# A transformer block with windowed attention and eight experts: new orders ahead of the mix, and another second norm at the end

## The chip, the cores and the metric

The kernel runs on the 8 cores of one Trainium2 chip. Each core computes 256 of the 2048 tokens and talks to no other core. The metric is the device time in microseconds (us) of the slowest core. Before the change the median of three runs is 46.33 us (46.25 to 46.45).

The text uses these names: TensorE (PE, its weight loads PEld), VectorE (DVE), ScalarE (ACT), GpSimd (POOL), SyncE (SP).

## The reference, cut to what matters

```python
xn = layernorm(x)                                   # no weights
# attention block on xn
h  = ln(xn, ln1_g, ln1_b)
q, k, v = split(h @ qkv_w + qkv_b)                  # 16 heads of 8
scores  = [q . shift(k, d) for d in 0..32, 48, 64, 96, 128, 192] * scale + pos_bias, masked
alpha   = softmax(scores)
flat    = sum_d alpha_d * shift(v, d)
gate    = sigmoid(h @ gate_w + gate_b)
x1      = xn + (flat * gate) @ out_w + out_b
ffn     = gelu(ln(x1, ln2_g, ln2_b) @ fc1_w + fc1_b) @ fc2_w + fc2_b
# eight experts on xn, the two best of a router
gu      = xn @ gate_up_proj[e] + gate_up_bias[e]    # halves: gate, up
act_e   = (clip(up, -7, 7) + 1) * g * sigmoid(1.702 g),  g = min(gate, 7)
moe     = sum_e w_e * (act_e @ down_proj[e] + down_bias[e])
out     = x + (x1 + ffn) + moe
```

## The kernel before, in words

A core holds its 256 tokens as two tiles of 128. Every instruction stream is written out by hand: each engine has one list of instructions, run in that order, and semaphores tie the lists together. There are no loops over data beyond the two tiles, the eight experts and the four 512-column banks of near scores; order in the file is order on the engine.

The work around the change, in stages:

- **Near attention (0 to 32 back).** Scores of eight blocks lie in four PSUM banks. VectorE takes their maxima (`near_max`) and transposes their exponentials (`near_transpose(0..3)`, L573), ScalarE forms the exponentials (`near_weights`, `last_weights`), TensorE multiplies them with the values (`near_values(0..3)`, L874). GpSimd masks the maxima (L322) and TensorE turns them by token (`maxima_to_tokens`, L861).
- **Far attention (48, 64, 96, 128, 192 back).** GpSimd multiplies q with the five shifted keys, a tile at a time (`far_scores(0)`, `far_scores(1)`, L298); VectorE sums (`far_score_sum`, L631), takes the maximum (L637), joins it with the near one (L642) and forms exponents (L643, L645, semaphore `expo_sh`). ScalarE takes exp (L455, L456). The products with the values (`far_values`) are shared: VectorE does three offsets of tile 0 and five of tile 1 (L650), GpSimd two of tile 0 (L304).
- **Sum and mix.** VectorE scales the near part (L659), sums tile 1's far part by a reduction (L663), TensorE sums tile 0's far part with an identity (`far_sum`, L845), VectorE adds both (L666, L669), takes the reciprocal (L672) and normalizes into `o` (L675). TensorE transposes `o` (L912), VectorE forms `mix_t` (L682).
- **Experts.** `experts_in(e)` on TensorE (L823) fills a bank; ScalarE writes the up half with its bias (`up_out`, L424) and the activated gate half `th` (`glu_out`, L418). The up half is clipped, on GpSimd for e < POOL_CLIPS = 2 (L330), else on VectorE (`clip(e)`, L578). VectorE multiplies (`times_gate(e)`, L588), GpSimd multiplies by the router's weight (`times_weight(e)`, L312), and TensorE adds `experts_out(e)` (L836) to a sum bank.
- **End.** TensorE forms attention's output (L920), VectorE x1 (L690) and its statistics (L694, L697), ScalarE the root (L465, between two table loads that stand behind L462 and L467), VectorE the reciprocal (L702) and the normalized `z2` (L706). TensorE transposes z2 into two banks (L929), VectorE and ScalarE copy one each with ln2's weights (L710, L469). Then fc1 (L937), Gelu (L473), the last `experts_out`, fc2 (L946), the final additions on VectorE (L717, L722), and two stores.

The semaphore that closes the expert sum (`outs_ps`) and fc2 stand on one queue: TensorE issues `experts_out(7)` ahead of fc2, so fc2 can't start before GpSimd has finished `times_weight(7)`.

Of the kernel before, what the change touches and what calls it, by code (L numbers as in the profile page):

```python
# [19 lines left out]
HN = HD + 1  # L20
# [14 lines left out]
POOL_CLIPS = 2  # L35
# [27 lines left out]
def build(nc, x_own, x_halo, xt, first_consts, w_first, w_gate, late_consts, router, gate_up, down, down_bias, fc1, fc2, out_w, out, w_rows):  # L63
# [3 lines left out]
    with ExitStack() as ctx:  # L67
        def sb(name, shape, dt=fp32):
            return ctx.enter_context(nc.sbuf_tensor(name, shape, dt))
# [32 lines left out]

        stats = sb("stats", [128, TILES, 6])
# [24 lines left out]
        prod = sb("prod", [128, OWN_TILES, NFAR, HEADS, HD + 1])  # L128
        heads_prod = prod[:, :, :, :, 0:HD]
# [5 lines left out]
        ofar = sb("ofar", [128, HEADS, HN])  # L135
        o_sum = sb("o_sum", [128, OWN_TILES, HEADS, HN])
# [25 lines left out]
        def bank(b, c0=0, c1=512):  # L162
            return ps[:, 512 * b + c0:512 * b + c1]
# [5 lines left out]
        B_OT, B_ATTN, B_Z2, B_FC1, B_FC2 = 5, 4, (3, 5), (2, 6, 4, 0), (1, 3)  # L169
# [4 lines left out]
        FAR_SUM = bank(B_NTOK, 64, 64 + HEADS * HN)  # L174
# [6 lines left out]
                 "near_exp nmask_done probt_done v_ps v_done far_ps far_ev far_shift far_bias far_prod sfar_sum sfar_done ntok_ps expo_sh expo_done "  # L181
                 "far_exp far_pv far_pv_pool ofar_done far_sum_ps near_part o_add linv_done o_ps o_done o_tr mix_done attn_ps x1_read stats2 sd2_done rs2_done z2_done z2_tr h2_a "
                 "h2_b fc1_ps hid_done fc2_ps outs_ps sum_done y_done w_tr wt_done w_stored wrep_in0 wrep_in1 gu_ps u_done th_done "
# [3 lines left out]
        with nc.Block() as block:  # L187
# [44 lines left out]
            def _(pool):  # L232
# [58 lines left out]
                P.tensor_scalar(prod[:, :, :, :, HD], cl[:, C_FAR:C_OBR].rearrange(  # L291
                    "p (t f h) -> p t f h", t=OWN_TILES, f=NFAR), 1.0, 0.0, ALU.mult, ALU.add).then_inc(S["far_bias"], 1)

                def far_scores(t):
                    pool.wait_ge(S["qtok_done"], 1)
                    pool.wait_ge(S["far_ev"], 2)
                    pool.wait_ge(S["far_shift"], 16 * 2 * len(SHIFTS))
                    P.tensor_tensor(heads_prod[:, t], q_tok[:, t, :].rearrange("p (h d) -> p h d", d=HD).unsqueeze(  # L298
                        1).to_broadcast([128, NFAR, HEADS, HD]), kvf[:, 4 * t + 2:4 * t + 2 + NFAR, 0, :].rearrange(
                            "p f (h d) -> p f h d", d=HD), ALU.mult).then_inc(S["far_prod"], 1)  # L300

                def far_values():
                    pool.wait_ge(S["far_exp"], 1)
                    P.tensor_tensor(heads_prod[:, 0, 3:5],  # L304
                                    prod[:, 0, 3:5, :, HD].unsqueeze(3).to_broadcast([128, 2, HEADS, HD]),
                                    kvf[:, 5:7, 1, :].rearrange("p f (h d) -> p f h d", d=HD), ALU.mult
                                    ).then_inc(S["far_pv_pool"], 1)
# [12 lines left out]

                pool.wait_ge(S["near_max"], SC_BANKS)
# [16 lines left out]
            def _(act):  # L338
                A = nc.scalar

                def col(c):
                    return cb[:, c:c + 1]
# [112 lines left out]
                A.activation(prod[:, :, :, :, HD], expo[:, :, 0:NFAR, :], ACT.Exp).then_inc(S["far_exp"], 1)  # L455
# [3 lines left out]
                for e in range(3, EXPERTS):  # L459
# [19 lines left out]
            def _(dve):  # L479
# [8 lines left out]
                def col(c):  # L488
                    return cb[:, c:c + 1]
# [138 lines left out]
                def far_score_sum(t):  # L628
                    dve.wait_ge(S["far_bias"], 1)
                    dve.wait_ge(S["far_prod"], t + 1)  # L630
                    V.tensor_reduce(sfar[:, t], prod[:, t], AX.X, ALU.add).then_inc(S["sfar_sum"], 1)  # L631

                far_score_sum(0)
                near_transpose(3)
# [11 lines left out]
                clip(2)  # L646
                dve.wait_ge(S["far_exp"], 1)

                def far_values(t, n):
# [9 lines left out]
                V.tensor_tensor(o_sum[:], O_NEAR.rearrange("p t (h n) -> p t h n", n=HN),  # L659
                                expo[:, :, NFAR, :].unsqueeze(3).to_broadcast([128, OWN_TILES, HEADS, HN]), ALU.mult  # L660
                                ).then_inc(S["near_part"], 1)
                dve.wait_ge(S["far_pv"], 2)
                V.tensor_reduce(ofar[:], prod[:, 1].rearrange("p f h n -> p h n f"), AX.X, ALU.add).then_inc(S["ofar_done"], 1)  # L663
                dve.wait_ge(S["near_part"], 1)
                dve.wait_ge(S["far_sum_ps"], 1)
                V.tensor_tensor(o_sum[:, 0], o_sum[:, 0], FAR_SUM.rearrange("p (h n) -> p h n", n=HN), ALU.add  # L666
                                ).then_inc(S["o_add"], 1)
                dve.wait_ge(S["ofar_done"], 1)
                V.tensor_tensor(o_sum[:, 1], o_sum[:, 1], ofar[:], ALU.add).then_inc(S["o_add"], 1)  # L669
                clip(3)  # L670
                dve.wait_ge(S["o_add"], 2)
                V.reciprocal(linv[:], o_sum[:, :, :, HD]).then_inc(S["linv_done"], 1)  # L672
                dve.wait_ge(S["linv_done"], 1)
                for t in (1, 0):
                    V.tensor_tensor(o[:, t, :].rearrange("p (h d) -> p h d", d=HD), o_sum[:, t, :, 0:HD],  # L675
                                    linv[:, t, :].unsqueeze(2).to_broadcast([128, HEADS, HD]), ALU.mult
                                    ).then_inc(S["o_done"], 1)
# [26 lines left out]
                dve.wait_ge(S["rs2_done"], 1)  # L704
                for t in range(OWN_TILES):
                    V.tensor_scalar(z2[:, t, :], x1[:, t, :], mv[:, t, 0:1], rs[:, 0, t:t + 1], ALU.subtract, ALU.mult  # L706
                                    ).then_inc(S["z2_done"], 1)
                times_gate(6)
                dve.wait_ge(S["z2_tr"], 1)
                V.tensor_scalar(h2_t[:, 0:128], bank(B_Z2[0], 0, 128), col(C_G2), col(C_B2), ALU.mult, ALU.add  # L710
                                ).then_inc(S["h2_a"], 1)
# [14 lines left out]
            def _(pe):  # L726
# [112 lines left out]
                def far_sum():  # L839

                    pe.wait_ge(S["expo_sh"], 1)
                    pe.wait_ge(S["far_pv"], 1)
                    pe.wait_ge(S["far_pv_pool"], 1)
                    for f in range(NFAR):
                        last = E.matmul(FAR_SUM, ident, prod[:, 0, f].rearrange("p h n -> p (h n)"), start=(f == 0),  # L845
                                        stop=(f == NFAR - 1), skip_group_check=True)
                    last.then_inc(S["far_sum_ps"], 1)

# [68 lines left out]
                pe.wait_ge(S["u_done"], 5)  # L917
                pe.wait_ge(S["th_done"], 5)
# [5 lines left out]
                for e in range(5):  # L924
                    experts_out(e)

                pe.wait_ge(S["z2_done"], OWN_TILES)
                for t in range(OWN_TILES):
                    E.transpose(bank(B_Z2[t], 0, 128), z2[:, t, :], ident).then_inc(S["z2_tr"], 1)  # L929
                experts_out(5)  # L930
                pe.wait_ge(S["h2_a"], 1)
                pe.wait_ge(S["h2_b"], 1)
# [6 lines left out]
                for e in range(6, EXPERTS):  # L939
                    last = experts_out(e)  # L940
# [90 lines left out]
```

## Time and profile before

| | |
|---|---|
| median of 3 runs | 46.33 us (46.25 to 46.45) |
| the profiled execution | 46.09 us, span of its slowest core 44.2 us |
| the cores' spans | 43.7 to 44.2 us, granted clock 0.996 to 1.0 |
| busy, share of the span | TensorE 83%, VectorE 74%, ScalarE 64%, GpSimd 52% |

The profile's page gives shares over the whole span. The chain of waits follows the work that ended last back through the engines, and the timeline lists instructions by start; a row that ends in "x2" holds two instructions in a row of one line, with their total time. A time that stands in front of a row counts from the start of the span of the core in question, core 4 where nothing else is said.

### The profile page before, as it was taken

Reading aid. Unit: us, or ns where it says so; the run is one execution under the profiler, and the core shown is the slowest. Engines: PE = TensorE matmul, PEld = TensorE weight load, DVE = VectorE, ACT = ScalarE, POOL = GpSimd, SP = SyncE. Lnnn points to the kernel's source line nnn. Section 1 sums busy time; section 2 is a strip of 40 time slices with the busy share of each in tenths; the row PEclk is TensorE's granted clock in tenths of the full one; section 3 lists DMA queues with packets and bytes.
Section 4 is the critical chain, followed back from the end, with each engine's and each line's share of the span. In section 5 each row is a group of like instructions: output and inputs, shape, how many; then the busy total and the mean of one; then the engine's idle time right before and its main releaser. Section 6 shows DMA issues by size and latency. Waiting matters only on the chain.

```text
span 44.2 us, 1055 instructions; the slowest of 8 cores (43.7 to 44.2 us)
## 1 busy us (share of the span) xinstructions
PE 36.7 (83%) x370; PEld 26.3 (60%) x370; DVE 32.5 (74%) x88; ACT 28.4 (64%) x67; POOL 23.0 (52%) x43
## 2 busy tenths in 40 slices
PE   0999589999996999499999959979988828999800
PEld 0323046788884868099698449837953224889600
DVE  2003995799979799999689699999999998304310
ACT  0940339799599579999930999993991864690000
POOL 5700429975008899899997440007799266500000
PEclk9999999999999999999999999999999999999999
DMA  0399279898829996698314995740000000000021
GB/s 0 55 331 242 52 214 242 161 188 239 348 101 209 260 250 117 145 278 209 125 51 159 282 297 161 104 145 30 9 0 0 0 0 0 7 15 0 0 70 49
DMA packets 3622, 5.69 MB, mean 129 GB/s; under 512 B 528, under 2 KB 2592, under 8 KB 3616
## 3 DMA queue, kind: packets, MB, share of 16 engines
q1 hardware_dynamic: 3328, 5.42, 48.4%
q10 hardware_dynamic: 288, 0.20, 1.5%
q8 instruction: 3, 0.05, 0.7%
q14 instruction: 3, 0.02, 0.3%
HBM read 4.55 MB, written 0.14 MB: 106 GB/s over the span
## 4 chain that ended last, share of the span: by engine, by line
DVE 40%; PE 21%; ACT 14%; issue 8%; DMA 7%; POOL 4%; POOLq 0%; DVEq 0%
DMA xo<-in_x_own 7%; PE ps L937 4%; PE ps L946 4%; ACT vbd L432 4%; ACT prob L411 4%; DVE th L588 3%; DVE prod L650 3%; PE ps L836 3%; DVE kvf L551 2%; ACT prob L402 2%; DVE kbd L545 2%; PE ps L744 2%; DVE z L706 2%; DVE sfar L631 2%; PE ps L823 2%
## 5 line engine op out<-in xcount | busy, mean ns | idle before, releaser
L312 POOL TENSOR_TENSOR act_w<-th,w_rep 128x256 f32<-128x256 f32 x8 | 6.2, 786 | 6.6 <-DVE th L588 6.6
L823 PE MATMUL ps<-xn_t,gu 128*128 128x256 f32 x32 | 8.0, 389 | 0.0
L823 PEld LDWEIGHTS ps<-xn_t,gu 128*128 128x128 f32 x32 | 5.7, 189 | 0.7
L731 PE MATMUL ps<-warm 128*128 128x512 bf16 x12 | 4.5, 536 | 1.2 <-DVE warm L491 1.2
L836 PE MATMUL ps<-act_w,down_sb 128*128 128x256 f32 x16 | 4.7, 399 | 0.3 <-POOL act_w L312 0.2
L787 PE MATMUL ps<-kbd,qm 128*128 128x256 f32 x16 | 3.9, 388 | 0.4 <-ACT ps L357 0.4
L588 DVE SCALAR_TENSOR_TENSOR th<-th,up 128x256 f32<-128x256 f32 x8 | 4.1, 546 | 0.1
L424 ACT ACTIVATE up<-ps,up_bias 128x256 f32<-128x256 f32 x8 | 3.7, 482 | 0.8 <-PE ps L823 0.8
L418 ACT ACTIVATE th<-ps,wa 128x256 f32<-128x256 f32 x8 | 3.7, 494 | 0.0
L836 PEld LDWEIGHTS ps<-act_w,down_sb 128*128 128x128 f32 x16 | 2.7, 189 | 1.7 <-POOL act_w L312 1.5
L731 PEld LDWEIGHTS ps<-warm 128*128 128x128 bf16 x12 | 1.5, 132 | 3.4 <-issue 1.6
L787 PEld LDWEIGHTS ps<-kbd,qm 128*128 128x128 f32 x16 | 2.9, 189 | 1.0 <-ACT qm L386 0.6
L298 POOL TENSOR_TENSOR prod<-q_tok,kvf 128x640 f32<-128x640 f32 x2 | 3.1, 1550 | 0.2 <-DMA kvf<-kvf 0.2
L573 DVE STREAM_TRANSPOSE prob_t<-prob 128x512 f32<-128x512 f32 x4 | 2.8, 694 | 0.4 <-ACT prob L411 0.4
L874 PE MATMUL ps<-vbd,prob_t 128*32 128x36 f32 x128 | 2.3, 200 | 0.7 <-ACT vbd L432 0.7
L874 PEld LDWEIGHTS ps<-vbd,prob_t 128*32 128x32 f32 x128 | 2.0, 112 | 1.3 <-ACT vbd L432 1.0
L562 DVE TENSOR_REDUCE nmax<-ps 128x8 f32<-128x512 f32 x4 | 2.7, 669 | 0.0
L503 DVE BATCH_NORM_STATS2 stats<-xo 128x6 f32<-128x128 f32 x2 | 0.5, 286 | 2.9 <-DMA xo<-in_x_own 2.9
L402 ACT ACTIVATE prob<-prob 128x512 f32<-128x512 f32 x3 | 1.9, 631 | 0.8 <-DVE prob L567 0.7
L473 ACT ACTIVATE hid<-ps,wa 128x256 f32<-128x256 f32 x4 | 1.8, 473 | 0.8 <-PE ps L937 0.8
L357 ACT COPY ps<-ca 128x512 f32<-128x512 f32 x4 | 2.2, 594 | 0.0
L330 POOL TENSOR_SCALAR up<-up 128x256 f32<-128x256 f32 x2 | 2.1, 1066 | 0.2
(137 smaller groups left out, 84.3 us busy)
## 6 DMA issues: line engine op xcount, KB each, us to landing
gu<-in_gate_up SPq DMA_DIRECT2D x2, 512.0 KB, 9.0
w_rep<-w_rows SPq DMA_DIRECT2D x2, 512.0 KB, 5.9
kvf<-kvf SPq DMA_DIRECT2D x3, 192.0 KB, 3.0
down_sb<-in_down SPq DMA_DIRECT2D x1, 512.0 KB, 7.0
fc_sb<-in_fc SPq DMA_DIRECT2D x2, 256.0 KB, 6.6
ca<-in_first_consts SPq DMA_DIRECT2D x1, 256.0 KB, 6.0
wa<-in_w_first SPq DMA_DIRECT2D x1, 211.0 KB, 3.5
cl<-in_late_consts SPq DMA_DIRECT2D x1, 196.0 KB, 6.9
```

Source lines behind the costliest of these rows:

```text
L298: P.tensor_tensor(heads_prod[:, t], q_tok[:, t, :].rearrange("p (h d) -> p h d", d=HD).unsqueeze(1).to_broadcast([128, NFAR, HEADS, HD]), ...
L312: P.tensor_tensor(act_w[:, e, :], th[:, e, :], w_rep[:, e, :], ALU.mult).then_inc(S["act_done"], 1)
L402: A.activation(prob[:, b, :], prob[:, b, :], ACT.Exp).then_inc(S["near_exp"], 1)
L418: A.activation(th[:, e, :], bank(B_GU[e % len(B_GU)], 0, OWN), ACT.Gelu_apprx_sigmoid, bias=col(C_GU + 2 * e)).then_inc(S["th_done"], 1)
L424: A.activation(up[:, e, :], bank(B_GU[e % len(B_GU)], OWN, 2 * OWN), ACT.Identity, bias=up_bias[:, e:e + 1]).then_inc(S["u_done"], 1)
L573: V.transpose(prob_t[:, SC_BLOCKS * b:SC_BLOCKS * b + SC_BLOCKS].rearrange("p s g w -> p (s g w)"), prob[:, b, :]).then_inc(S["probt_done" ...
L588: V.scalar_tensor_tensor(out=th[:, e, :], in0=th[:, e, :], scalar=TOP, in1=up[:, e, :], op0=ALU.min, op1=ALU.mult).then_inc(S["gu_act"], 1)
L731: last = E.matmul(bank(b), warm[:, 0:128], warm[:], start=True, stop=True, skip_group_check=True)
L787: last = E.matmul(sc[b][:, i].rearrange("p g w -> p (g w)"), qm[:, s].rearrange("p j r -> p (j r)"), kbd[:, :, BLOCK * s:BLOCK * s + WINDO ...
L823: last = E.matmul(bank(B_GU[e % len(B_GU)], OWN * half, OWN * half + OWN), gu[:, e, INNER * half:INNER * half + INNER], xn_t[:], start=Tru ...
L836: return E.matmul(bank(B_ACC, 0, OWN), down_sb[:, e, :], act_w[:, e, :], start=False, stop=(e == EXPERTS - 1), skip_group_check=True)
L874: last = E.matmul(O_NEAR[32 * g:32 * g + 32, t, VB * hg:VB * hg + VB], prob_t[:, s, hg, BLOCK * half:BLOCK * half + BLOCK], vbd[:, s + hal ...
```

## The change

On VectorE, `near_transpose(3)` moves behind the far exponents; one of the ten far score products comes from GpSimd to VectorE; the far products are shared the other way round (GpSimd four offsets of tile 0; VectorE five of tile 1 and one of tile 0); the reduction, the identity sum on TensorE and two additions give way to three additions over `prod`, which has a sixth slot for the near part. `clip(3)` and `clip(2)` go to GpSimd (POOL_CLIPS = 4). On TensorE `experts_in(1)` comes ahead of the near values and `near_values(3)` behind `experts_in(4)`. At the end, x1 comes right behind `times_gate(2)`; z2 is formed on ScalarE ahead of the Gelu table, from a scale and a shift; both transposes go to one bank and one VectorE copy; gates 3 and 4 stand between the shift and that copy, clips and gates 5 to 7 behind it.

The diff, shortened; lines in plain words stand for code that is told above.

```diff
-POOL_CLIPS = 2
+POOL_CLIPS = 4
-        prod = sb("prod", [128, OWN_TILES, NFAR, HEADS, HD + 1])
+        prod = sb("prod", [128, OWN_TILES, NFAR + 1, HEADS, HN])
...
@@ gpsimd
                 far_scores(0)
+                far_scores(1)        # now NFAR - t offsets: five of tile 0, four of tile 1
                 pool.wait_ge(S["near_max"], SC_BANKS)
                 P.tensor_tensor(nmax_m...
-                far_scores(1)
-                for e in range(POOL_CLIPS):
-                    clip e
-                pool.wait_ge(S["sfar_done"], 1)
-                far_values()                       # offsets 3, 4 of tile 0
+                clip(0)
+                far_values(0, 1)                   # offsets 1 to 4 of tile 0
+                for e in range(1, POOL_CLIPS):
+                    clip(e)
                 for e in range(EXPERTS):
                     times_weight(e)
@@ scalar
                 A.activation(sd[:, 0, 0:OWN_TILES], mv[:, 0:OWN_TILES, 1], ACT.Sqrt, bias=EPS
                              ).then_inc(S["sd2_done"], 1)
+                act.wait_ge(S["x1_read"], 1)
+                act.wait_ge(S["rs2_done"], 2)
+                for t in range(OWN_TILES):
+                    A.activation(z2[:, t, :], x1[:, t, :], ACT.Identity, bias=z2_shift[:, t:t + 1], scale=rs[:, 0, t:t + 1]
+                                 ).then_inc(S["z2_done"], 1)
                 A.activation(scratch[:, 2:3], warm[:, 0:1], ACT.Gelu)
-                act.wait_ge(S["z2_tr"], 2)
-                A.activation(h2_t[:, 128:], bank(B_Z2[1], 0, 128), ACT.Identity, bias=col(C_B2), scale=col(C_G2)
-                             ).then_inc(S["h2_b"], 1)
@@ vector
                 far_score_sum(0)
-                near_transpose(3)
+                V.tensor_tensor(heads_prod[:, 1, NFAR - 1], q_tok[:, 1, :]..., kvf[:, 5 + NFAR, 0, :]..., ALU.mult
+                                ).then_inc(S["last_prod"], 1)
+                dve.wait_ge(S["last_prod"], 1)
                 far_score_sum(1)
...
-                clip(2)
+                near_transpose(3)
                 dve.wait_ge(S["far_exp"], 1)
-                far_values(0, 3)
                 far_values(1, NFAR)
+                far_values(0, 1)
                 dve.wait_ge(S["expo_done"], 1)
                 dve.wait_ge(S["o_ps"], 1)
-                V.tensor_tensor(o_sum[:], O_NEAR..., ALU.mult).then_inc(S["near_part"], 1)
-                V.tensor_reduce(ofar[:], prod[:, 1]..., AX.X, ALU.add)
-                V.tensor_tensor(o_sum[:, 0], o_sum[:, 0], FAR_SUM..., ALU.add)
-                V.tensor_tensor(o_sum[:, 1], o_sum[:, 1], ofar[:], ALU.add)
-                clip(3)
-                V.reciprocal(linv[:], o_sum[:, :, :, HD])
+                V.tensor_tensor(prod[:, :, NFAR], O_NEAR..., ALU.mult).then_inc(S["near_part"], 1)
+                dve.wait_ge(S["near_part"], 1)
+                dve.wait_ge(S["far_pv"], OWN_TILES)
+                dve.wait_ge(S["far_pv_pool"], 1)
+                V.tensor_tensor(prod[:, :, 0:3], prod[:, :, 0:3], prod[:, :, 3:6], ALU.add).then_inc(S["o_add"], 1)
+                for i in (1, 2):
+                    dve.wait_ge(S["o_add"], i)
+                    V.tensor_tensor(prod[:, :, 0], prod[:, :, 0], prod[:, :, i], ALU.add).then_inc(S["o_add"], 1)
+                dve.wait_ge(S["o_add"], 3)
+                V.reciprocal(linv[:], prod[:, :, 0, :, HD])
...
                 mix_t
-                clip(4)
                 times_gate(2)
-                times_gate(3)
-                times_gate(4)
                 x1, statistics
-                clip(5)
-                clip(6)
+                clip(4)
                 dve.wait_ge(S["sd2_done"], 1)
                 V.reciprocal(rs[:, 0, 0:OWN_TILES], sd[:, 0, 0:OWN_TILES]).then_inc(S["rs2_done"], 1)
+                dve.wait_ge(S["rs2_done"], 1)
+                V.scalar_tensor_tensor(out=z2_shift[:], in0=mv[:, 0:OWN_TILES, 0], scalar=-1.0, in1=rs[:, 0, 0:OWN_TILES],
+                                       op0=ALU.mult, op1=ALU.mult).then_inc(S["rs2_done"], 1)
+                times_gate(3)
+                times_gate(4)
+                dve.wait_ge(S["z2_tr"], 1)
+                V.tensor_scalar(h2_t[:], bank(B_Z2, 0, OWN), col(C_G2), col(C_B2), ALU.mult, ALU.add
+                                ).then_inc(S["h2_done"], 1)
+                clip(5)
                 times_gate(5)
-                z2[:, 0, :], z2[:, 1, :] (V.tensor_scalar, subtract and multiply)
+                clip(6)
                 times_gate(6)
-                V.tensor_scalar(h2_t[:, 0:128], bank(B_Z2[0], 0, 128), ...)
                 clip(7)
                 times_gate(7)
@@ tensor
                 weights_to_rows()
+                experts_in(1)
                 near_values(0)
                 near_values(1)
-                experts_in(1)
                 experts_in(2)
                 near_values(2)
-                near_values(3)
                 maxima_to_tokens()
                 experts_in(3)
                 experts_in(4)
+                near_values(3)
                 open_sum()
-                far_sum()
...
                 experts_in(7)
                 attention's output, waits for u_done 5 and th_done 5 moved behind it
-                experts_out(0) to (4), z2 transposes (banks 3 and 5), experts_out(5), fc1, experts_out(6), (7), fc2
+                experts_out(0) to (2), z2 transposes (both bank 3), experts_out(3), fc1, experts_out(4) to (7), fc2
```

## Rows read from the trace of the kernel before

**Rows 1.** The chain that ended last: share of the span by engine.

```profile
DVE 40%; PE 21%; ACT 14%; issue 8%; DMA 7%; POOL 4%; POOLq 0%; DVEq 0%
```

**Rows 2.** The same chain's last pieces: start, us, what.

```profile
39.20 0.86 PE ps L836 x4
40.06 1.80 PE ps L946 x16
...
41.88 0.29 DVE y_t L722
```

**Rows 3.** Timeline, VectorE ahead of the mix: start, us, engine, line, operation [idle before].

```profile
22.25 0.90 DVE L631 TENSOR_REDUCE sfar<-prod 128x80 f32<-128x720 f32 x1
...
23.65 0.19 DVE L642 TENSOR_TENSOR nall<-ps,nfar 128x32 f32<-128x32 f32 x1
...
24.86 0.56 DVE L650 TENSOR_TENSOR prod<-prod,kvf 128x384 f32<-128x384 f32 x1 [0.35 <-ACT prod L455]
...
24.86 1.77 DVE L650 TENSOR_TENSOR prod<-prod,kvf 128x384 f32<-128x384 f32 x2 [0.35 <-ACT prod L455]
...
26.55 0.44 DVE L659 TENSOR_TENSOR o_sum<-ps,expo 128x288 f32<-128x288 f32 x1
...
28.86 0.35 DVE L672 RECIPROCAL linv<-o_sum 128x32 f32<-128x32 f32 x1
...
29.24 0.49 DVE L675 TENSOR_TENSOR o<-o_sum,linv 128x128 f32<-128x128 f32 x2
```

**Rows 4.** Timeline, GpSimd from 18 us on.

```profile
18.31 1.56 POOL L298 TENSOR_TENSOR prod<-q_tok,kvf 128x640 f32<-128x640 f32 x1 [0.20 <-DMA kvf<-kvf]
...
24.97 0.98 POOL L304 TENSOR_TENSOR prod<-prod,kvf 128x256 f32<-128x256 f32 x1 [0.93 <-ACT prod L455]
...
32.09 0.84 POOL L312 TENSOR_TENSOR act_w<-th,w_rep 128x256 f32<-128x256 f32 x1 [0.36 <-DVE th L588]
...
36.55 0.72 POOL L312 TENSOR_TENSOR act_w<-th,w_rep 128x256 f32<-128x256 f32 x1 [0.49 <-DVE th L588]
...
38.04 0.73 POOL L312 TENSOR_TENSOR act_w<-th,w_rep 128x256 f32<-128x256 f32 x1 [0.76 <-DVE th L588]
```

**Rows 5.** Timeline of core 0: GpSimd's clips, and VectorE beside them.

```profile
21.52 2.21 POOL L330 TENSOR_SCALAR up<-up 128x256 f32<-128x256 f32 x2 [0.22 <-ACT up L424]
...
23.45 0.33 DVE L643 TENSOR_TENSOR expo<-sfar,nall 128x160 f32<-128x160 f32 x1
```

**Rows 6.** Timeline, VectorE behind the mix.

```profile
32.26 0.94 DVE L588 SCALAR_TENSOR_TENSOR th<-th,up 128x256 f32<-128x256 f32 x1
...
33.13 0.41 DVE L690 TENSOR_TENSOR x<-ps,xn_b 128x256 f32<-128x256 f32 x1
...
34.82 0.40 DVE L588 SCALAR_TENSOR_TENSOR th<-th,up 128x256 f32<-128x256 f32 x1
...
36.89 0.53 DVE L578 TENSOR_SCALAR up<-up 128x256 f32<-128x256 f32 x1
...
37.53 0.43 DVE L588 SCALAR_TENSOR_TENSOR th<-th,up 128x256 f32<-128x256 f32 x1
```

**Rows 7.** Timeline, ScalarE.

```profile
12.38 1.14 ACT L386 ACTIVATE qm<-ps,q_bias,q_scale 128x128 f32<-128x128 f32 x3
...
31.41 0.47 ACT L418 ACTIVATE th<-ps,wa 128x256 f32<-128x256 f32 x1
...
31.89 1.28 ACT L462 ACT_TABLE_LOAD   x1
...
34.38 0.20 ACT L465 ACTIVATE sd<-mv 128x2 f32<-128x2 f32 x1 [0.99 <-DVE mv L697]
```

**Rows 8.** Timeline, TensorE, and a VectorE copy of 256 columns.

```profile
7.24 0.54 DVE L532 TENSOR_SCALAR h_t<-ps,wa 128x256 f32<-128x256 f32 x1 [0.49 <-PE ps L744]
...
30.86 0.71 PE L920 MATMUL ps<-outw,mix_t 128*128 128x128 f32 x4
...
36.20 0.44 PE L929 MATMUL ps<-xo,z 128*128 128x128 f32 x2 [0.97 <-DVE z L706]
```

More of the change, by code:

```diff
@@ L100, in build @@
         gate_bias = sb("gate_bias", [128, 1])
+        z2_shift = sb("z2_shift", [128, OWN_TILES])
         stats = sb("stats", [128, TILES, 6])
@@ L126, in build @@
         prob_t = sb("prob_t", [128, BLOCKS, HG, WINDOW])
-        prod = sb("prod", [128, OWN_TILES, NFAR, HEADS, HD + 1])
-        heads_prod = prod[:, :, :, :, 0:HD]
+        prod = sb("prod", [128, OWN_TILES, NFAR + 1, HEADS, HN])
+        heads_prod = prod[:, :, 0:NFAR, :, 0:HD]
         sfar = sb("sfar", [128, OWN_TILES, NFAR, HEADS])
@@ L168, in build @@
         B_GU, B_ACC = (6, 0, 1, 2, 3), 7
-        B_OT, B_ATTN, B_Z2, B_FC1, B_FC2 = 5, 4, (3, 5), (2, 6, 4, 0), (1, 3)
+        B_OT, B_ATTN, B_Z2, B_FC1, B_FC2 = 5, 4, 3, (2, 6, 4, 0), (1, 3)
         sc = [bank(b).rearrange("p (s g w) -> p s g w", s=SC_BLOCKS, g=HG) for b in range(SC_BANKS)]
@@ L289, in _ @@
                                 ALU.add).then_inc(S["xnb_done"], 1)
-                P.tensor_scalar(prod[:, :, :, :, HD], cl[:, C_FAR:C_OBR].rearrange(
+                P.tensor_scalar(prod[:, :, 0:NFAR, :, HD], cl[:, C_FAR:C_OBR].rearrange(
                     "p (t f h) -> p t f h", t=OWN_TILES, f=NFAR), 1.0, 0.0, ALU.mult, ALU.add).then_inc(S["far_bias"], 1)
@@ L297, in far_scores, with far_values @@
                     pool.wait_ge(S["far_shift"], 16 * 2 * len(SHIFTS))
-                    P.tensor_tensor(heads_prod[:, t], q_tok[:, t, :].rearrange("p (h d) -> p h d", d=HD).unsqueeze(
-                        1).to_broadcast([128, NFAR, HEADS, HD]), kvf[:, 4 * t + 2:4 * t + 2 + NFAR, 0, :].rearrange(
+                    n = NFAR - t
+                    P.tensor_tensor(heads_prod[:, t, 0:n], q_tok[:, t, :].rearrange("p (h d) -> p h d", d=HD).unsqueeze(
+                        1).to_broadcast([128, n, HEADS, HD]), kvf[:, 4 * t + 2:4 * t + 2 + n, 0, :].rearrange(
                             "p f (h d) -> p f h d", d=HD), ALU.mult).then_inc(S["far_prod"], 1)
-                def far_values():
+                def far_values(t, f):
                     pool.wait_ge(S["far_exp"], 1)
[L304 to L307, printed above, removed]
+                    P.tensor_tensor(heads_prod[:, t, f:NFAR],
+                                    prod[:, t, f:NFAR, :, HD].unsqueeze(3).to_broadcast([128, NFAR - f, HEADS, HD]),
+                                    kvf[:, 4 * t + 2 + f:4 * t + 2 + NFAR, 1, :].rearrange("p f (h d) -> p f h d", d=HD),
+                                    ALU.mult).then_inc(S["far_pv_pool"], 1)
                 def times_weight(e):
@@ L325, in _, with clip @@
                                 ).then_inc(S["nmask_done"], 1)
-                far_scores(1)
-                for e in range(POOL_CLIPS):
+                def clip(e):
                     pool.wait_ge(S["u_done"], e + 1)
@@ L630, in far_score_sum @@
                     dve.wait_ge(S["far_prod"], t + 1)
-                    V.tensor_reduce(sfar[:, t], prod[:, t], AX.X, ALU.add).then_inc(S["sfar_sum"], 1)
+                    V.tensor_reduce(sfar[:, t], prod[:, t, 0:NFAR], AX.X, ALU.add).then_inc(S["sfar_sum"], 1)
                 far_score_sum(0)
-                near_transpose(3)
+                dve.wait_ge(S["far_ev"], 2)
+                dve.wait_ge(S["far_shift"], 16 * 2 * len(SHIFTS))
+                V.tensor_tensor(heads_prod[:, 1, NFAR - 1], q_tok[:, 1, :].rearrange("p (h d) -> p h d", d=HD),
+                                kvf[:, 5 + NFAR, 0, :].rearrange("p (h d) -> p h d", d=HD), ALU.mult
+                                ).then_inc(S["last_prod"], 1)
+                dve.wait_ge(S["last_prod"], 1)
                 far_score_sum(1)
@@ L653, in far_values @@
                                     ).then_inc(S["far_pv"], 1)
-                far_values(0, 3)
                 far_values(1, NFAR)
+                far_values(0, 1)
                 dve.wait_ge(S["expo_done"], 1)
                 dve.wait_ge(S["o_ps"], 1)
-                V.tensor_tensor(o_sum[:], O_NEAR.rearrange("p t (h n) -> p t h n", n=HN),
+                V.tensor_tensor(prod[:, :, NFAR], O_NEAR.rearrange("p t (h n) -> p t h n", n=HN),
                                 expo[:, :, NFAR, :].unsqueeze(3).to_broadcast([128, OWN_TILES, HEADS, HN]), ALU.mult
                                 ).then_inc(S["near_part"], 1)
-                dve.wait_ge(S["far_pv"], 2)
-                V.tensor_reduce(ofar[:], prod[:, 1].rearrange("p f h n -> p h n f"), AX.X, ALU.add).then_inc(S["ofar_done"], 1)
                 dve.wait_ge(S["near_part"], 1)
[L665 to L669, printed above, removed]
-                clip(3)
-                dve.wait_ge(S["o_add"], 2)
-                V.reciprocal(linv[:], o_sum[:, :, :, HD]).then_inc(S["linv_done"], 1)
+                dve.wait_ge(S["far_pv"], OWN_TILES)
[5 more added lines that the diff above has]
+                dve.wait_ge(S["o_add"], 3)
+                V.reciprocal(linv[:], prod[:, :, 0, :, HD]).then_inc(S["linv_done"], 1)
                 dve.wait_ge(S["linv_done"], 1)
                 for t in (1, 0):
-                    V.tensor_tensor(o[:, t, :].rearrange("p (h d) -> p h d", d=HD), o_sum[:, t, :, 0:HD],
+                    V.tensor_tensor(o[:, t, :].rearrange("p (h d) -> p h d", d=HD), heads_prod[:, t, 0],
                                     linv[:, t, :].unsqueeze(2).to_broadcast([128, HEADS, HD]), ALU.mult
@@ L837, in experts_out @@
                                     stop=(e == EXPERTS - 1), skip_group_check=True)
[L839 to L847, printed above, removed]
                 def weights_to_rows():
@@ L923, in _ @@
                 E.matmul(bank(B_ACC, 0, OWN), outw[:], mix_t[:], start=False, stop=False, skip_group_check=True)
-                for e in range(5):
+                for e in range(3):
                     experts_out(e)
+                pe.wait_ge(S["u_done"], 5)
+                pe.wait_ge(S["th_done"], 5)
                 pe.wait_ge(S["z2_done"], OWN_TILES)
                 for t in range(OWN_TILES):
[L929 to L932, printed above, removed]
+                    last = E.transpose(bank(B_Z2, 128 * t, 128 * t + 128), z2[:, t, :], ident)
+                last.then_inc(S["z2_tr"], 1)
+                experts_out(3)
+                pe.wait_ge(S["h2_done"], 1)
                 pe.wait_ge(S["fc1_in"], 16)
@@ L938, in _ @@
                              start=True, stop=True).then_inc(S["fc1_ps"], 1)
-                for e in range(6, EXPERTS):
+                for e in range(4, EXPERTS):
                     last = experts_out(e)
```

20 lines of the change are left out of this document (4 added, 16 removed).

## The prediction

> **What bounds the kernel now.** First I looked at the spans and granted clocks of the cores: the clock is full and the cores lie within 0.5 us, so only order and waiting count. Then the chain of waits: VectorE has 40% of it, twice TensorE's share [rows 1]. It ends with the last two expert outputs, fc2 and one addition [rows 2]. Last the timelines of each engine from 18 us on, since the change is one of order. They show three stretches. Ahead of the mix VectorE is the chain: second far sum at 22.25, `nall` at 23.65, far products at 24.86, near part at 26.55, reciprocal at 28.86, `o` at 29.24 [rows 3]. Behind the mix attention's output is done at 31.57 (30.86 + 0.71) [rows 8], yet x1 starts at 33.13, because VectorE first does gates 2 to 4 [rows 6]. Then root, z2, fc1; and at the end `experts_out(6)` and `(7)` stand behind fc1, though `times_weight(7)` was done at 38.77 (38.04 + 0.73) [rows 4]. So before, the end waits for the second norm and the experts have slack.
>
> One thing decides much of the sum. A VectorE operation with two inputs in SBUF and a GpSimd operation with two inputs don't run side by side. VectorE's two far products take 0.56 for 384 elements and 1.77 in all; GpSimd's ran from 24.97 to 25.95, and VectorE's 640 elements end 0.68 behind that [rows 3, 4]. A gate (L588) takes 0.40 alone, but 0.94 beside `times_weight`, ending at 33.20, 0.27 behind the GpSimd end of 32.93; a VectorE clip that met one took 0.53 [rows 4, 6]. So whichever comes second waits to the end of the other, then needs its 1.03 ns per element: (0.56 - 0.33) / (384 - 160), from the 384 and the 160 of L643 [rows 3, 5].
>
> **The change, part by part** (times of core 4 in the profiled execution).
>
> *Far exponents.* GpSimd's second score product starts at 19.87 and has 512 elements: between 0.72 for 256 and 1.56 for 640 [rows 4] that is 1.28, to 21.15. VectorE's one moved product waits for that and ends at about 21.3; the second sum starts there and not at 22.25, since the transposition ahead of it is gone. From sum to `nall` is 1.40, from `nall` to the far products 1.21 [rows 3]: `nall` at 22.70, products at 23.91. The moved transposition (694 ns by the page's groups) fills the time in which VectorE had a clip and 0.35 of idling. The earlier `experts_in(1)` on TensorE lies in a hole ahead of the near values; `maxima_to_tokens` loses `near_values(3)` from ahead of it, so I cost both at nothing; if it is late, each 0.1 is 0.1. Gain 0.95.
>
> *Far products.* GpSimd started 0.11 behind VectorE [rows 3, 4], so it waits for VectorE's 640 (0.68), does 512 (1.28) to about 25.85, and VectorE's last 128 follow to 26.0. If GpSimd wins instead, the sum is the same to 0.05. The near part starts at 25.92 and not 26.55: 0.63 is left.
>
> *Sum.* Before, near part to reciprocal is 2.31 (28.86 - 26.55). After: near part 0.44; an addition of 864 elements, 0.33 + 704 x 1.03 ns = 1.06; two of 288, 0.46 each; a handover of 0.03 behind each (28.86 + 0.35 to 29.24): 2.54, reciprocal at 28.46. TensorE's sum by identity goes, but VectorE's reduction covered it. Gain left: 0.40. This is the unknown: GpSimd now runs `clip(1)` to `clip(3)` beside these additions, from 25.85 to about 29.1 (2.21 for two [rows 5]), where it idled before. One row shows a two-input VectorE operation beside the end of a clip: on core 0 the clips run from 21.52 to 23.73, L643 starts at 23.45 and takes 0.33, with no stretch; had it waited to 23.73 and then done 160 elements, it would end at 23.9 and not 23.78 [rows 5]. So I take no hold. Bounds: nothing, to 1.95 (a rival, below); below nothing there is no room, as the additions depend on each other.
>
> *x1.* `o` to attention's output keeps its order: 31.57 - 0.40 = 31.17. `times_gate(2)`, held by `times_weight(0)`, ends by 30.9, so x1 starts at 31.2: 1.93 earlier. Gates 3 and 4 and a clip went from its front.
>
> *Root and z2.* Before, the root came 1.25 behind x1's start, right at the end of the statistics [rows 6, 7], which are now done by 32.4. ScalarE isn't ready: the gate half of expert 7 (L418) moves only by 0.40, to 31.01, then the table load to 31.49 and 32.77, a dummy root (0.1 until the next can start), root 32.87 to 33.07 [rows 7]. Now the root waits for the load: gain 1.51. Reciprocal and shift, 0.15 and 0.16 with handovers, to 33.45. Two ScalarE z2 by the three of L386, 0.45 + 0.38 [rows 7], to 34.33 (bounds of the pair: 0.76 to 1.14). Transpositions start at 34.38, before at 36.20, and take 0.44, to 34.82, and one copy 0.54 to 35.39 [rows 8]. Gates 3 and 4 lie in VectorE's wait for ScalarE. fc1 starts at 35.45. The second table load (1.28) stands behind z2 and ends by 35.7, ahead of the first Gelu at 36.2.
>
> *Experts at the end.* Now clips and gates 5, 6, 7 all stand behind the copy; before it was one pair. Clip 5 35.30 to 35.58; a gate starts 0.11 behind its clip (36.89 + 0.53 to 37.53 [rows 6]), so gate 5 35.69 to 36.09; clip 6 36.02 to 36.31; `times_weight(5)`, 0.08 behind its gate (37.96 to 38.04), 36.17 to 36.90. Gate 6 would start at 36.42, is held, and ends 0.28 behind: 37.18. Clip 7 37.11; `times_weight(6)` 37.26 to 38.00; gate 7 held to 38.28; `times_weight(7)` 38.36 to 39.09 [rows 4, 6]. That is 0.32 later than before. `experts_out(7)`, alone, with its weight load bare: 0.06 for the handover, and between 0.43 (half of the 0.86 of two) and 0.86; taken 0.69; end 39.84 for 40.06 [rows 2]. fc2 (1.80) and the addition follow as before.
>
> **Sum.** The last addition moves from 41.88 to 41.66, 0.22. The profiled execution took 46.09 (span 44.2), 0.24 under the median; I take the difference from the median: 46.33 - 0.22 = 46.11. An x1 that comes 1.93 earlier ends as 0.2, because the experts take over the end.
>
> **Rivals.**
> *A. The clips on GpSimd hold VectorE.* Then the addition of 864 waits for `clip(1)` (to 26.95), the next for `clip(2)`, the third for `clip(3)`: reciprocal at about 30.4, 1.95 later than in my sum, and all behind it too: 48.05. If only the first part of each clip holds, about half: 47.1. It decides from 0.45 of holding on, past which the kernel is slower. For it: other GpSimd operations hold to their end. Against: L643 beside a clip's last 0.28; nothing shows the rest of a clip.
> The Trainium skill (SBUF — State Buffer, "SBUF: two separate sides") says that the pair of ports which VectorE and GpSimd share is locked for a whole instruction, and the loser blocks fully. By that rule this rival is the forecast; the trace agrees for `times_weight` and the far products, and not for the clip beside L643.
> *B. The end doesn't alternate.* If gates 6 and 7 aren't held, gate 7 ends at 37.5 and GpSimd at 38.3; fc1 (2.0 by the page's groups, from 35.45) and four expert outputs at 0.43 end at about 39.2, fc2 and the addition follow: 41.0, which is 45.45. For it: each hold hangs on some 0.2 us of phase. Against: gate 6 comes 0.25 after `times_weight(5)` has begun.
> *C. Nothing to be measured*, as the gain ahead of the mix is lost to a late `nall` or late products, and the end's hold adds the same: 46.3 to 46.6.
>
> **How the numbers follow.** My sum 0.52, with its own range 45.8 to 46.4; A 0.25 (half of it near 47.1); B 0.13; C 0.10. A measurement can tell about 0.5%, 0.23 us: faster is under 46.10, slower over 46.56. My sum lies on that edge: half of it (0.26), B and 0.02 of the rest are faster: 0.41. The other 0.24 of it and 0.08 of C are the same: 0.32. A and what is left: 0.27. The range goes from just under B to just over A's half: 45.3 to 47.3.
>
> **What would show it.** Right: `nall` near 22.7; the three additions back to back at 1.06, 0.46, 0.46; x1 near 31.2; the root directly behind the load and its dummy; gates 6 and 7 at 0.7 or more; `experts_out(7)` waiting for GpSimd, fc2 idle before it. Additions of over 0.8 where 0.46 is due show A; gates of 0.4 and an expert sum that waits for fc1 show B; `nall` waiting for L861 shows C.

## The result: 48.05 us, slower

The changed kernel took 48.05 us (median of four executions, 46.92 to 49.57) against 46.29 us of the kernel before on the same chip: a ratio of 1.0196, with an interval from 1.0131 to 1.0261. (Every ratio here leaves out the executions that were disturbed most; the medians don't: the ratio is worth 0.91 us, while the medians differ by 1.76.) Of the numbers forecast, neither the time of 46.1 us nor the range up to 47.3 us holds.

The page of the profiled execution (46.92 us, slowest core 7): TensorE and its granted clock in the 40 slices of 1.13 us, then the chain that ended last, by engine; and core 7 in the list of cores.

```profile
PE   0999999999996999999999596199913899999900
...
PEclk9999999999999999999999999999999955589999
...
DVE 41%; PE 35%; ACT 8%; issue 7%; POOL 4%; DVEq 0%; POOLq 0%; ACTq 0%
```

```profile
core 7: 45.1 us, clock 0.962
```

TensorE's part of the chain went from 21% to 35% [rows 1]. The clock is at half in three slices (5), soon after two slices (the 1 and the 3 behind 999) in which TensorE had little to do. Before, it was full in all slices. The chain's last pieces on core 7 (start, us, what) show what that does:

```profile
31.47 1.28 ACT L465
...
33.55 0.89 ACT z L473 x2
34.44 0.14 issue
34.57 0.43 PE ps L925 x2
...
35.62 3.14 PE ps L933 x8
38.76 2.27 PE ps L843 x8
41.03 1.80 PE ps L942 x16
...
42.85 0.29 DVE y_t L729
```

Before, the pieces ahead of fc2 were two expert outputs of 0.86 together [rows 2]. Now fc1 (L933) alone is a piece of 3.14, and all four last expert outputs follow it in 2.27, none waiting for GpSimd. The same stretch in TensorE's timeline, and TensorE in windows of 2 us (length, busy time, matmuls, granted clock, DMA share, GB/s):

```profile
34.57 0.41 PE L925 MATMUL ps<-xo,z 128*128 128x128 f32 x2 [1.69 <-ACT z L473]
...
35.62 3.14 PE L933 MATMUL ps<-h_t,fc_sb 128*128 128x256 f32 x8 [0.16 <-DVE h_t L713]
```

```profile
32.00:34.00 2.00, 0.88 (x5) 1.00 0.00 0
34.00:36.00 2.00, 1.27 (x6) 1.00 0.00 0
36.00:38.00 2.00, 2.00 (x7) 0.58 0.01 4
38.00:40.00 2.00, 2.00 (x6) 0.57 0.00 0
40.00:42.00 2.00, 2.00 (x16) 1.00 0.03 8
```

TensorE idled for 1.69 us ahead of z2's transpositions, where it had idled 0.97 before [rows 8]. Then, while it was busy without a pause, it was granted 0.58 and 0.57 in the mean of four microseconds, a mix of full and half (2.4 and 1.2 GHz). The Trainium skill (TensorE: Matmul & The Clock Gate, "Part 1: The HAM clock gate") says that full speed isn't TensorE's resting state: idleness takes it to 1.2 GHz and work brings 2.4 GHz back. These windows agree.

Not all cores fell. In the four executions 9 of 32 core executions show a mean clock below 0.99, and each execution had at least one. In the profiled execution the time from `nall` to the last addition is 19.15 to 19.19 us on the seven cores that didn't fall; on core 7 it is 20.16. So a fall costs 1.00 us there. Before, this time was 18.21 to 18.24.

So two numbers stand to be explained: the fall, and what the change does without it. Without it, `nall` is 0.98 earlier in the median of the cores (22.59 for 23.57) and what follows 0.93 longer, which leaves a gain of 0.05. The slowest core counts, though, and of the cores with full clock the slowest, core 0, ends its last addition at 42.52, where before the slowest ended at 41.93. Why core 0 is late stands in the part on the prediction.

A fall of 1.00 covers the ratio. The median has some 0.8 more: in two of the four executions the slowest core, a fallen one, took 46.8 and 47.7 us, for 45.1 in the profiled one. Of these two no trace was kept, so that part stays open.

### The profile page after: what moved, and what is told of

It reads as the page before. It is cut to its first block, busy times and chain, and to the rows that moved or that the text cites. A ratio compares the mean times of both kernels' runs of the same rounds, so it can differ in the third digit from the quotient of the medians.

```text
span 45.1 us, 1036 instructions; the slowest of 8 cores (43.6 to 45.1 us)
## 1 busy us (share of the span) xinstructions
PE 37.3 (83%) x360; PEld 26.7 (59%) x360; DVE 32.0 (71%) x86; ACT 28.8 (64%) x68; POOL 25.7 (57%) x45
## 4 chain that ended last, share of the span: by engine, by line
DVE 41%; PE 35%; ACT 8%; issue 7%; POOL 4%; DVEq 0%; POOLq 0%; ACTq 0%
PE ps L738 11%; PE ps L933 7%; DVE prob_t L578 5%; PE ps L843 5%; DVE prod L660 4%; PE ps L942 4%; ACT L465 3%; DVE nmax L567 3%; DVE kvf L556 2%; DVE prod L675 2%; DVE kbd L550 2%; DVE prod L678 2%; PE ps L751 2%; DVE sfar L636 2%; ACT z L473 2%
## 5 line engine op out<-in xcount | busy, mean ns | idle before, releaser
L738 PE MATMUL ps<-warm 128*128 128x512 bf16 x12 | 5.0, 589 | 1.2 <-DVE warm L496 1.2
L330 POOL TENSOR_SCALAR up<-up 128x256 f32<-128x256 f32 x4 | 4.5, 1124 | 0.5 <-ACT up L427 0.2
L843 PEld LDWEIGHTS ps<-act_w,down_sb 128*128 128x128 f32 x16 | 3.5, 226 | 0.7
L933 PE MATMUL ps<-h_t,fc_sb 128*128 128x256 f32 x8 | 3.1, 563 | 0.2 <-DVE h_t L713 0.2
L297 POOL TENSOR_TENSOR prod<-q_tok,kvf 128x640 f32<-128x640 f32 (+1 forms) x2 | 2.8, 1416 | 0.3 <-DMA kvf<-kvf 0.3
L933 PEld LDWEIGHTS ps<-h_t,fc_sb 128*128 128x128 f32 x8 | 2.0, 263 | 1.0 <-DVE h_t L713 0.6
```

Source lines behind the costliest of these rows:

```text
L738: last = E.matmul(bank(b), warm[:, 0:128], warm[:], start=True, stop=True, skip_group_check=True)
L843: return E.matmul(bank(B_ACC, 0, OWN), down_sb[:, e, :], act_w[:, e, :], start=False, stop=(e == EXPERTS - 1), skip_group_check=True)
L933: E.matmul(bank(B_FC1[f], 0, OWN), fc1_sb[:, 128 * f:128 * f + 128], h2_t[:], start=True, stop=True).then_inc(S["fc1_ps"], 1)
```

## The experiments

My theory: TensorE's idle stretch while ScalarE does root and z2 lets the clock fall, and this is the loss. The rivals: the idle stretch ahead of `o`'s transpositions (1.39, where before it was 0.31) does it; or the clock has nothing to do with the change, and the new orders are slower by themselves.

**Late matmuls.** Six bf16 matmuls whose result nobody uses, behind the first three expert outputs:

```
                 for e in range(3):
                     experts_out(e)
+                zeros(6, B_OT)
```

> Six idle matmuls (bf16, 128 x 512, into the bank of o's transposition, which is free by then) behind experts_out(2) on TensorE; nothing else changes. Theory 1 (the second idle stretch of TensorE, 1.7 us between experts_out(2) and z2's transpositions, lets the granted clock fall to half on a core here and there): no core under 0.99, last addition on every core as on the undisturbed cores of the changed kernel, 46.0 to 46.3, that is 0.99 to 1.00 of before. Theory 2 (the gaps together, the one ahead of the mix too): some cores still fall, 46.5 to 48. Theory 3 (the clock falls for another reason, and the order of the experts at the end is what costs): no change against the changed kernel, 1.02 of before.

Measured: 46.73 us over ten executions, ratio 1.0068 (1.0024 to 1.0111), and 0 of 80 core executions under 0.99. TensorE on core 4, and one window of it:

```profile
33.23 1.24 PE L738 MATMUL ps<-warm 128*128 128x512 bf16 x5
34.86 0.41 PE L926 MATMUL ps<-xo,z 128*128 128x128 f32 x2 [0.39 <-ACT z L473]
...
35.91 1.99 PE L934 MATMUL ps<-h_t,fc_sb 128*128 128x256 f32 x8
...
39.61 0.70 PE L843 MATMUL ps<-act_w,down_sb 128*128 128x256 f32 x2 [0.38 <-POOL act_w L312]
```

```profile
36.00:38.00 2.00, 2.00 (x10) 1.00 0.05 12
```

The useless work leaves 0.39 of the idle stretch, fc1 takes 1.99 again, and the last expert output waits for GpSimd as forecast. From `nall` to the last addition it is still 19.16, as on the cores that hadn't fallen: the matmuls only take the falls away. The time is still not below the kernel before, which the expectation had wrong. By the median of the cores the two kernels should be equal without falls; the 0.31 by which this one is slower (0.0068 of 46.3) is of the size of what late single cores cost (`nall` waits 0.50 for the maxima on core 2 here, and the slowest last addition stands at 42.13 for 41.93), but no run separates that.

**Early matmuls, and both.** Five such matmuls ahead of `o`'s transpositions, alone and with the late ones:

```
                 experts_in(6)
+                pe.wait_ge(S["expo_sh"], 1)
+                zeros(5, B_NTOK)
```

> Only the five matmuls ahead of the mix; the stretch between experts_out(2) and z2's transpositions stays empty. Theory 1 (only the later stretch lets the clock fall; late filling left none of 80 core executions under 0.99, the changed kernel had 9 of 32): falls as in the changed kernel, two cores of eight in an execution, each 1.0 us longer, 47 to 48. Theory 2 (both stretches together): fewer falls, 46.5.

> The same six matmuls, and five more behind experts_in(6), where TensorE waits 1.4 us for o (into the bank of the maxima, which VectorE has read). Theory 1: as with the late filling alone, 0.99 to 1.00 of before, at most 0.1 us different. Theory 2: only now no core under 0.99 and 46.0 to 46.3. Theory 3: 1.02 of before.

Early ones alone: 47.77 us, ratio 1.0125 (1.0026 to 1.0224), 5 of 32 fallen in three of the four executions, and a fallen core takes 20.16 to 20.18. The early stretch was down to 0.31 and the falls stayed, so it isn't the cause. Both: 47.23 us, 1.0127 (1.0038 to 1.0216); 1 of 32 fell, in the middle of the kernel and not at fc1 (more on such a fall below). Beside the late matmuls the early ones gain nothing; the time is 0.5 above that of the late ones alone, where 0.1 at most was expected, with intervals that overlap.

**The halves of the change.** Front only has the new orders ahead of the mix and the old end; end only the reverse.

> The new orders ahead of the mix with the old end (clip 4, gates 2 to 4 ahead of x1, z2 on VectorE, two banks). By my sum o comes 0.40 us earlier and all behind it: 45.9, 0.991 of before. Theory 1: no fall of the clock, since the 1.7 us stretch behind the mix isn't there, 45.9. Theory 2: falls if the early gap of 1.4 us is enough by itself, 46.5 to 48. Theory 3: 45.9.

> The old orders ahead of the mix with the new end. On undisturbed cores the end's own gain is my sum's 0.22 less the 0.40 from the front: 0.2 us slower, 46.5. Theory 1: the clock falls as in the changed kernel, 47 to 48.5. Theory 2: no fall, as the early gap isn't there, 46.5. Theory 3: 46.5 to 47, with no tie to the clock.

Front only: 46.47 us, ratio 0.9934 (0.9873 to 0.9995); 2 of 80 fallen, both in one execution. End only: 47.45 us over four, too scattered for an interval; 9 of 32 fallen. On cores with full clock `nall` to the last addition is 18.79 and 18.60, for 18.23 before. So the front gains 0.31 (0.87 at `nall` in the median of the cores, less 0.56 behind it; the forecast had 0.40 at the reciprocal), and the end by itself loses 0.37 (by the forecast's numbers, from the reciprocal to the last addition, it lost 0.18: 13.20 for the 13.02 of before). The two idle stretches, of front only on core 4 and of end only on core 0:

```profile
35.99 0.44 PE L924 MATMUL ps<-xo,z 128*128 128x128 f32 x2 [0.97 <-DVE z L712]
```

```profile
34.77 0.41 PE L931 MATMUL ps<-xo,z 128*128 128x128 f32 x2 [1.69 <-ACT z L471]
```

The falls come with the end and its 1.69.

**A gap in the kernel before.** Nothing of the change; three expert outputs are moved from ahead of z2's transpositions to behind them:

```
-                for e in range(5):
+                for e in range(2):
                     experts_out(e)
...
-                experts_out(5)
+                for e in range(2, 6):
+                    experts_out(e)
```

> The kernel before with three matmul pairs moved: experts_out(2) to (4) go from ahead of z2's transpositions to behind them, so that TensorE idles from about 32.9 to 36.2 there. Nothing of the change is in it. The three pairs come into the path: 3 x 0.43 = 1.3 us. Theory 1: falls on at least as many cores as in the changed kernel, so 47.6 without a fall and 48.6 with one. Theory 3 (something else of the change lets the clock fall): no falls, 47.6.

Measured: 49.94 us over five executions, 39 of 40 core executions fallen. Core 3:

```profile
36.13 0.44 PE L929 MATMUL ps<-xo,z 128*128 128x128 f32 x2 [3.33 <-DVE z L706]
36.40 3.02 PE L836 MATMUL ps<-act_w,down_sb 128*128 128x256 f32 x8
39.21 2.49 PE L938 MATMUL ps<-h_t,fc_sb 128*128 128x256 f32 x8
```

```profile
34.00:36.00 2.00, 0.00 (x0) 1.00 0.00 0
36.00:38.00 2.00, 1.87 (x8) 0.75 0.02 4
38.00:40.00 2.00, 2.00 (x6) 0.50 0.00 0
```

The one core with full clock took 18.23 + 0.90 (1.3 was expected), the fallen ones 1.52 to 1.68 more than that. An idle stretch alone brings the fall, without the new order. A fall costs more here than in the change, where the two windows above withhold as much, (1 - 0.58) x 2 + (1 - 0.57) x 2 = 1.70 us of work at full clock: there a core with full clock waits for GpSimd at the end, and a part of the 1.70 falls into that wait; here nothing waits between z2's transpositions and fc2.

**A better order.** The gates back into VectorE's waiting, and an expert output back ahead of z2's transpositions; first with four idle matmuls beside, then without them, then that once more on another chip:

```
+                times_gate(3)            # ahead of x1
...
-                times_gate(3)
                 times_gate(4)
+                clip(5)
+                times_gate(5)
+                clip(6)
...                                       # the copy of z2
-                clip(5)
-                times_gate(5)
-                clip(6)
                 times_gate(6)
...                                       # TensorE
-                for e in range(3):
+                for e in range(4):
```

> The changed kernel with gate 3 ahead of x1 (the root waits 0.39 us for its table load in any case), gate 4, clip 5, gate 5 and clip 6 ahead of the copy of z2's transposition, in VectorE's wait of 0.89 us; experts_out(3) ahead of the transpositions, (4) behind them, and four idle matmuls to fill. By the rows of the changed kernel: times_weight(7) ends 1.3 earlier, TensorE then is the end (fc1, three expert outputs, fc2): last addition 1.2 us earlier than on the undisturbed cores of the changed kernel, 45.1, 0.975 of before, no falls by theory 1. If the blocked gates delay the copy, 0.3 of it is lost.

> The same without the four idle matmuls. TensorE's idle stretch is then 1.2 us (experts_out(3) lies in it) and not 1.7. Theory 1: fewer falls than in the changed kernel; where there is none 45.1, else 46.

> The changed kernel with gate 3 ahead of x1 and gate 4, clip 5, gate 5, clip 6 ahead of the copy, experts_out(3) ahead of z2's transpositions, without idle matmuls, once more with more rounds. From the last traces (exponent to last addition 18.10 on every core, for 19.16 in the changed kernel and 18.23 before, where the exponents came 0.95 later): 1.08 us under before, 45.3, 0.977; no fall from fc1 on.

Without idle matmuls: 45.69 us, ratio 0.9822 (0.9737 to 0.9906), 0 of 32 fallen; again: 45.53 us, ratio 0.9759 (0.971 to 0.9808), with falls in one execution only, on cores 0 to 3. It is faster than both kernels, though 45.1 and 45.3 were expected. From `nall` to the last addition it takes 18.08 to 18.14: 1.06 less than the change on cores with full clock. Core 3 of the first of these two, TensorE and then VectorE's last gates:

```profile
35.45 0.41 PE L925 MATMUL ps<-xo,z 128*128 128x128 f32 x2 [0.87 <-ACT z L473]
...
36.50 1.99 PE L933 MATMUL ps<-h_t,fc_sb 128*128 128x256 f32 x8 [0.20 <-DVE h_t L716]
```

```profile
34.99 0.78 DVE L593 SCALAR_TENSOR_TENSOR th<-th,up 128x256 f32<-128x256 f32 x1
...
36.36 0.48 DVE L593 SCALAR_TENSOR_TENSOR th<-th,up 128x256 f32<-128x256 f32 x1
...
37.15 0.78 DVE L593 SCALAR_TENSOR_TENSOR th<-th,up 128x256 f32<-128x256 f32 x1
```

The idle stretch is 0.87. The last `times_weight` ends 2.24 behind fc1's start, in the change 3.64, since one gate and its weight now go ahead of the copy.

With the four idle matmuls the same order gave 46.89 us (45.1 was expected), scattered from 45.3 to 48.46, with 4 of 32 fallen. Its profiled execution shows a fall that has another origin (core 6: GpSimd, then TensorE and its windows):

```profile
20.67 2.76 POOL L297 TENSOR_TENSOR prod<-q_tok,kvf 128x640 f32<-128x640 f32 x2 [2.37 <-DMA kvf<-kvf]
```

```profile
23.99 0.32 PE L858 MATMUL ps<-nmax_m,cl 128*32 128x16 f32 x16 [1.99 <-POOL nmax_m L323]
24.24 3.68 PE L830 MATMUL ps<-xn_t,gu 128*128 128x256 f32 x8
```

```profile
22.00:24.00 2.00, 0.01 (x4) 1.00 0.06 13
24.00:26.00 2.00, 2.00 (x20) 0.57 0.65 174
26.00:28.00 2.00, 2.00 (x13) 0.58 0.96 316
28.00:30.00 2.00, 2.00 (x38) 1.00 0.43 165
```

Far keys came late, GpSimd waited 2.37 for them and TensorE 1.99 for GpSimd, and then the clock fell. So the idle matmuls aren't needed in this order, and one late transfer can bring a fall elsewhere; the other cores of this execution took 18.09 to 18.37.

**The change again**, on the chip of the last comparison:

> The changed kernel as it is, on the chip of this comparison. Theory 1: two of eight cores in an execution fall under 0.99 in the stretch from fc1 on and are 1.0 us longer there; 47 to 48 against 46.3 to 46.5 before. Had the first runs been a chance of their chip, no falls and 46.3.

Measured: 48.19 us, ratio 1.0251 (1.0157 to 1.0345), 12 of 40 fallen, at least one in each execution; a fallen core 20.14 to 20.17, the others 19.16.

All of it in one table (idle: TensorE ahead of z2's transpositions; path: `nall` to the last addition in the median of the cores with full clock; both from the profiled executions, the falls from all). A core execution counts as fallen by its mean clock; where in the kernel it fell is known for the profiled executions alone. In these, all eight falls of the kernels with 1.69 begin behind this stretch:

| kernel | idle, us | fallen core executions | path, us |
|---|---|---|---|
| before | 0.97 | 3 of 304 beside the experiments | 18.23 |
| front only | 0.97 | 2 of 80 | 18.79 |
| better order, no idle matmuls (two runs) | 0.87 | 4 of 80, one execution | 18.10 |
| better order with idle matmuls | none | 4 of 32, the one traced elsewhere | 18.10 |
| change with late matmuls | 0.39 | 0 of 80 | 19.16 |
| change with both | 0.40 | 1 of 32, elsewhere | 19.16 |
| change with early matmuls | 1.69 | 5 of 32 | 19.17 |
| end only | 1.69 | 9 of 32 | 18.60 |
| the change, both runs | 1.69 | 21 of 72 | 19.16 |
| before with a gap | 3.33 | 39 of 40 | 19.13 |

The fallen cores bring the loss because the slowest of eight counts: at 21 of 72, each of the nine executions had one, and in each the slowest core was a fallen one. What stays open is why, at the same 1.69, one core falls and its neighbour doesn't; nor do the runs separate the idle time from the thin work around it. The Trainium skill (TensorE: Matmul & The Clock Gate, "Part 1: The HAM clock gate") says that the monitor of the activity runs freely and isn't set back by a kernel's start; that would let equal stretches end differently, but no run here tests it.

## Why the prediction was wrong, point by point

The numbers are core 7's, whose `nall` stands at 22.69, where the forecast had 22.70.

```profile
22.69 0.19 DVE L652 TENSOR_TENSOR nall<-ps,nfar 128x32 f32<-128x32 f32 x1
...
26.29 1.06 DVE L675 TENSOR_TENSOR prod<-prod 128x864 f32<-128x864 f32 x1
27.38 1.02 DVE L678 TENSOR_TENSOR prod<-prod 128x288 f32<-128x288 f32 x2
28.44 0.35 DVE L680 RECIPROCAL linv<-prod 128x32 f32<-128x32 f32 x1
...
31.26 0.42 DVE L695 TENSOR_TENSOR x<-ps,xn_b 128x256 f32<-128x256 f32 x1 [0.40 <-PE ps L914]
```

**Ahead of the mix: right on seven cores of eight.** `nall` came 0.98 earlier in the median (forecast 0.95; the same operation in [rows 3]). The additions stand back to back at 1.06 and two in 1.02 with their handover, and the reciprocal is at 28.44 (forecast 28.46). x1 started at 31.26 (31.2), behind attention's output and no longer behind gates [rows 6]. On core 0, though, `nall` waited for `maxima_to_tokens`, as TensorE stood still in the middle of the near values ahead of it:

```profile
22.49 0.55 PE L871 MATMUL ps<-vbd,prob_t 128*32 128x36 f32 x23 [0.99 <-issue]
```

```profile
23.33 0.19 DVE L652 TENSOR_TENSOR nall<-ps,nfar 128x32 f32<-128x32 f32 x1 [0.66 <-PE ps L858]
```

The forecast cost this term at nothing, and the wait is the sign that it had named for rival C. Before, two cores waited so, for 0.41 and 0.35; in the nine traces with the new front one to four cores do, for 0.18 to 1.11, each time after a halt ahead of the same matmul, for which the profile names no engine. So the latest `nall` of the eight cores came only 0.39 earlier (23.33 for 23.72), and what moved the slowest core was less than the median says. Why TensorE halts there stays open.

**Rival A, the clips that hold VectorE: refuted, though its price, 48.05, is the very time measured.** GpSimd's three clips on core 7:

```profile
25.82 3.59 POOL L330 TENSOR_SCALAR up<-up 128x256 f32<-128x256 f32 x3
```

They run over all three additions, which have the length forecast but for one: 1.06, 0.53 and 0.46. Of the clips the first and last take 1.06, as before, and the middle one 1.31. So running side by side costs VectorE 0.07 and not 1.95. The rule of the Trainium skill (SBUF — State Buffer, "SBUF: two separate sides"), by which the shared ports are locked for a whole instruction, doesn't describe this pair; beside `times_weight` the gates below do agree with it. A time that fits a rival is no proof of it: the place and the price must both be seen.

**Root behind the table load: right.** The load ended at 32.75 (31.47 + 1.28; forecast 32.77), its dummy root and the root followed at once, and the shift was done at 33.45 as forecast.

**z2 to fc1: mis-sized by 0.2.** z2 began at 33.55 (33.49), as ScalarE was 0.10 behind VectorE's shift, where I had taken 0.04. The pair took 0.88 (0.83). The transpositions stood 0.14 behind it (the piece "issue" at 34.44), where I had taken 0.05, so they began at 34.57 (34.38). Nothing after that made it good: fc1 at 35.62 (35.45). This is why the forecast gain of 0.22 is 0.05 in the median without the fall (0.98 less 0.93).

**Gates and weights at the end: right.** VectorE's gates 6 and 7, and GpSimd's last `times_weight`:

```profile
36.60 0.78 DVE L593 SCALAR_TENSOR_TENSOR th<-th,up 128x256 f32<-128x256 f32 x1
37.69 0.78 DVE L593 SCALAR_TENSOR_TENSOR th<-th,up 128x256 f32<-128x256 f32 x1
```

```profile
38.54 0.72 POOL L312 TENSOR_TENSOR act_w<-th,w_rep 128x256 f32<-128x256 f32 x1 [0.36 <-DVE th L593]
```

Both gates are held to 0.78, and the chain ends at 39.26, 3.64 behind fc1's start, the same distance as forecast (39.09 - 35.45). So rival B fell. The time it named, 45.45, is about that of the better order (45.53 and 45.69), which reaches it by shortening the alternation and not by phase. Rival C's time, 46.3 to 46.6, is about what the change takes where the clock holds (46.73 with the late matmuls), but mostly for another reason: 0.17 of the forecast gain of 0.22 is lost between the shift and fc1, and a late `nall` takes more on single cores.

**The step that failed** is the first: "the clock is full and the cores lie within 0.5 us, so only order and waiting count". I took the granted clock of the kernel before as a constant of the chip, while it answers to what the kernel gives TensorE to do. The change takes two of five expert outputs from ahead of z2's transpositions, and lets TensorE idle 1.69 instead of 0.97; I cost that at nothing, since TensorE wasn't the bound. With the fall it becomes the bound: fc1 takes 3.14 for 1.99, the four last expert outputs don't wait for GpSimd any more, and the last addition is 1.00 later. None of the rivals named this. The forecast, the 0.2 of z2 and one fall make 47.3, just the end of the range; what lies above it up to 48.05 is the part that stays open.

## What to carry to other kernels

When a change lets TensorE idle longer ahead of work on the path, cost its next matmuls at both levels of the clock (fc1 took 1.99 at full clock, and 3.04 to 3.68 on the eight fallen cores that were traced), even where the trace of before shows full clock throughout; and where the slowest core counts, a fall on one core in four is a fall in nearly every execution (21 of 72 here, in all nine). For the same reason look at the slowest core too, and not only at the median one. Keep some work for such a wait: here moving one expert output into it, with one gate moved ahead of the copy and one ahead of x1, made the kernel faster than before, while matmuls without use only took the falls away. And where two mechanisms have about the same price, look for the instruction that each one stretches before believing either.

## What the hardware showed that I had not expected

- TensorE's granted clock fell in 21 of 72 core executions of a kernel with an idle stretch of 1.69 us, and in 39 of 40 with one of 3.33; it came back to 1.00 within some four microseconds of unbroken work (0.58, 0.57, then 1.00), by when 1.00 us was lost, in the kernel with the gap up to 1.68.
- GpSimd's clips and VectorE's two-input additions run side by side: of three clips one took 1.31 us for 1.06, of three additions one 0.53 for 0.46.
- In these rows the handovers differ by their engines: 0.10 from VectorE to a ScalarE operation that reads its shift and scale from SBUF, 0.14 from ScalarE to TensorE, against 0.03 between VectorE's own operations.
